# Router logits from the transposed residual, with mean and deviation applied to the eight logits

### Which function is being tuned?

```python
x = x + recurrence(layernorm(x))
x = x + cross_attention(layernorm(x), ctx_768)
x = x + ffn(layernorm(x))

def layernorm(x): return (x - mean(x)) / sqrt(var(x) + 1e-5)

def ffn(xt, Wg, bg, W1, b1, W2, b2):          # xt: 800 x 256
    logits = xt @ Wg + bg                     # 800 x 8
    gate_vals, exp_idx = top_k(softmax(logits), 2)
    gate_vals = gate_vals / sum(gate_vals)
    # capacity 240 rows for each expert; a row's place is its order within the expert
    h = gelu(rows_of_expert @ W1 + b1)        # 240 x 1024
    ye = h @ W2 + b2                          # 240 x 256
    return gate-weighted sum of each token's two rows of ye
```

### Which lines change?

- The transposes and the logits products take the residual itself, `x_sb`. VectorE subtracts the mean times the column sums of the router's weights (`wsum`, made once by TensorE with a matrix of ones) and then scales by the deviation and adds the bias: two operations for each batch in place of one.
- Batch 7's transposes go to `bank[5]` and ahead of batch 6's logits; VectorE takes batch 7's residual and statistics ahead of batch 6's normalization; batch 7's normalization moves behind `hot`.
- The casts of the constants `lm_b`, `one_b`, `tokq[:, 0]` move from VectorE to ScalarE, ahead of the attention; the high parts of the normalized rows move from GpSimd to ScalarE.
- `KW_TAIL` goes from (4, 6, 22, 6, 20, 20, 8) to (0, 4, 2, 20, 0, 20, 8).
- Expert 0's rows are made one half of the features after the other, each half in banks of its own, and copied out half by half. Denominators and reciprocals of the gates move behind the one-hots of expert 0, and `kept` is made once for all experts.

```diff
-KW_START, KW_TURN, KW_TAIL = 45, (2, 0, 3, 1), (4, 6, 22, 6, 20, 20, 8)
+KW_START, KW_TURN, KW_TAIL = 45, (2, 0, 3, 1), (0, 4, 2, 20, 0, 20, 8)
...
+        def turn3_bank(b):
+
+            return bank[5] if b == B - 1 else bank[2 + b % 2]
...
-                pool.wait_ge(xn_ready, 2 * B + b + 1)
-                pool.tensor_copy(xn_hi[:, b, :], xn_sb[:, b, :]).then_inc(xn_hi_ready, 1)
                 pool.wait_ge(xn_hi_ready, b + 1)
...
+            def rows_high(b):
+
+                act.wait_ge(xn_ready, 2 * B + b + 1)
+                act.activation(xn_hi[:, b, :], xn_sb[:, b, :], ACT.Copy).then_inc(xn_hi_ready, 1)
...
+            act.wait_ge(ld_cst, 16)
+            act.activation(lm_b[:, :], cst[0:S, C_LM:C_LM + S], ACT.Copy)
+            act.activation(one_b[:, :], cst[0:S, C_ONE:C_ONE + S], ACT.Copy)
+            act.activation(tokq[:, 0, :], cst[0:S, C_TOKH:C_TOKH + KB], ACT.Copy)
+            act.activation(rows_b[:, :], cst[0:S, C_ROW:C_ROW + P], ACT.Copy).then_inc(consts_ready, 1)
...
                 if b >= 2:
                     turn3_evac(b - 2)
+                    rows_high(b - 2)
...
-                else:
+                elif b < B - 1:
                     pe.wait_ge(lg_ready, b - 1)
-                pe.wait_ge(xn_ready, 2 * B + b + 1)
+                pe.wait_ge(x3_ready, b + 1)
                 for k in range(KD):
-                    mm = pe.transpose(bank[2 + b % 2][:, k * S:(k + 1) * S], xn_sb[:, b, k * P:(k + 1) * P],
+                    mm = pe.transpose(turn3_bank(b)[:, k * S:(k + 1) * S], x_sb[:, b, k * P:(k + 1) * P],
                                       ident[0:S, 0:S])
...
+            turn3(B - 1)
             logits(B - 2)
             keep_clock(KW_TAIL[2], 4)
-            turn3(B - 1)
+            logits(B - 1)
             keep_clock(KW_TAIL[3], 4)
-            logits(B - 1)
             keep_clock(KW_TAIL[4], 4)
...
+            for k in range(KD):
+                for b in range(B):
+                    pe.wait_ge(xn_split, b + 1)
+                    pe.wait_ge(hot0_ready, b + 1)
+                    for part, src in (((6, xn_hi), (7, xn_lo)), ((2, xn_hi), (3, xn_lo)))[k]:
+                        mm = pe.matmul(bank[part][:, 0:CAP], src[:, b, k * P:(k + 1) * P],
+                                       hot0[0:S, b, :], start=b == 0, stop=b == B - 1, skip_group_check=True)
+                mm.then_inc((pe_xe0, pe_xeT)[k], 1)
...
-                dve.tensor_tensor(lg[:, b, :], bank[2 + b % 2][0:S, c:c + E], bg_sb[:, :],
-                                  ALU.add).then_inc(lg_ready, 1)
...
+                link(dve.scalar_tensor_tensor(lgu[:, b, :], wsum[:, :], mv[:, b, 0:1], turn3_bank(b)[0:S, c:c + E],
+                                              ALU.mult, ALU.add))
+                dve.wait_ge(rstd_ready, 2 * B + b + 1)
+                dve.scalar_tensor_tensor(lg[:, b, :], lgu[:, b, :], rstd[:, b:b + 1], bg_sb[:, :],
+                                         ALU.mult, ALU.add).then_inc(lg_ready, 1)
...
-            ln_scale(2, B - 2)
             logits_out(B - 4)
             x3_evac(B - 1)
+            ln_scale(2, B - 2)
             best(B - 4)
             logits_out(B - 3)
-            ln_scale(2, B - 1)
             best(B - 3)
...
-            dve.wait_ge(e2_ready, 1)
-            link(dve.tensor_scalar(den[:, :], e2[:, :], 1.0, None, ALU.add))
-            dve.reciprocal(gate[:, 0:B], den[:, :]).then_inc(gate0_ready, 1)
+            ln_scale(2, B - 1)
...
+            dve.wait_ge(e2_ready, 1)
+            link(dve.tensor_scalar(den[:, :], e2[:, :], 1.0, None, ALU.add))
+            dve.reciprocal(gate[:, 0:B], den[:, :]).then_inc(gate0_ready, 1)
             rows_of(1, E)
```

More of the change, by code:

```diff
@@ L117, in layer_kernel @@
         warm = sb("warm", [P, 5])
+        wsum = sb("wsum", [S, E])
+        lgu = sb("lgu", [S, B, E])
+        lm_b = sb("lm_b", [S, S], BF16)
+        one_b = sb("one_b", [S, S], BF16)
+        tokq = sb("tokq", [S, NQ, KB], BF16)
+        rows_b = sb("rows_b", [S, P], BF16)
         with ExitStack() as early:
@@ L140, in layer_kernel @@
         rows_sb = fb("rows_sb", [PE_DIM + 2, R_ALL])
-        stk = fb("stk", [3 * STK, S + D])
-        stk_r = fb("stk_r", [3 * STK, S + D], F32R)
         wl = fb("wl", [P, 5, KD, D])
@@ L170, in layer_kernel @@
         qT = fb("qT", [P, 2, T])
+        with ExitStack() as late:
+            stk = sb("stk", [3 * STK, S + D], F32, late)
+            stk_r = sb("stk_r", [3 * STK, S + D], F32R, late)
         probs = fb("probs", [S, 2, CP])
@@ L208, in layer_kernel @@
         hoth = sb("hoth", [S, E, 2, KB], BF16)
-        tokq = sb("tokq", [S, NQ, KB], BF16)
         rhs = sb("rhs", [S, NQ, NH, KB], BF16)
         hotl = sb("hotl", [S, KB, P], BF16)
-        rows_b = sb("rows_b", [S, P], BF16)
-        lm_b = sb("lm_b", [S, S], BF16)
-        one_b = sb("one_b", [S, S], BF16)
         slot_gate = sb("slot_gate", [HR, NH])
@@ L271, in layer_kernel @@
             sem(n) for n in ("xn_hi_ready", "xn_split", "hot0_ready", "map_read"))
-        rows_b_ready = sem("rows_b_ready")
+        consts_ready = sem("consts_ready")
+        pe_wsum = sem("pe_wsum")
         gate0_ready, gate_parts, hoth_ready = sem("gate0_ready"), sem("gate_parts"), sem("hoth_ready")
@@ L278, in layer_kernel @@
         pe_xeT, xe_hi, xe_lo = sem("pe_xeT"), sem("xe_hi"), sem("xe_lo")
+        pe_xe0, xe0_hi, xe0_lo = sem("pe_xe0"), sem("xe0_hi"), sem("xe0_lo")
         pe_hid, hid_ready, hid_hi_ready, hid_lo_ready = (
@@ L406, in _ @@
             pool.tensor_scalar(aeh[:, :], ae[:, :], 0.5, None, ALU.mult).then_inc(halves_ready, 1)
-            pool.memset(probs[:, :, C:CP], 0.0).then_inc(pad_ready, 1)
             for i, w in enumerate((L_GA, L_GX)):
@@ L428, in _ @@
                 rstd_of(1, b)
+            pool.wait_ge(pe_x2, 4)
+            pool.memset(probs[:, :, C:CP], 0.0).then_inc(pad_ready, 1)
             def split_rows(b):
-                pool.wait_ge(xn_ready, 2 * B + b + 1)
-                pool.tensor_copy(xn_hi[:, b, :], xn_sb[:, b, :]).then_inc(xn_hi_ready, 1)
                 pool.wait_ge(xn_hi_ready, b + 1)
@@ L439, in _ @@
                 rstd_of(2, b)
-                if b >= 2:
+                if 2 <= b < B - 2:
                     split_rows(b - 2)
-            split_rows(B - 2)
-            split_rows(B - 1)
+            for b in range(B - 4, B):
+                split_rows(b)
             pool.wait_ge(gate0_ready, 1)
@@ L512, in turn3_evac @@
                 act.activation(xnT[:, :, row_tok(b)],
-                               bank[2 + b % 2][:, 0:KD * S].rearrange("p (k t) -> p k t", k=KD),
+                               turn3_bank(b)[:, 0:KD * S].rearrange("p (k t) -> p k t", k=KD),
                                ACT.Copy).then_inc(turn3_ready, 1)
+            def rows_high(b):
+                act.wait_ge(xn_ready, 2 * B + b + 1)
+                act.activation(xn_hi[:, b, :], xn_sb[:, b, :], ACT.Copy).then_inc(xn_hi_ready, 1)
             def w_high(u, parts=1, part=0):
@@ L652, in _ @@
                     turn3_evac(b - 2)
+                    rows_high(b - 2)
             turn3_evac(B - 2)
-            act.wait_ge(ld_cst, 16)
-            act.wait_ge(pe_x3, B)
-            act.activation(rows_b[:, :], cst[0:S, C_ROW:C_ROW + P], ACT.Copy).then_inc(rows_b_ready, 1)
             turn3_evac(B - 1)
+            rows_high(B - 2)
             w_high(2, 4, 3)
@@ L660, in _ @@
             act.activation(e2[:, :], dlog[:, :], ACT.Exp).then_inc(e2_ready, 1)
+            rows_high(B - 1)
             load_table(4, ACT.Gelu_apprx_tanh)
             def xe_high(e):
+                if e == 0:
+                    act.wait_ge(pe_xe0, 1)
+                    act.activation(xeT_hi[0][:, 0, :], bank[6][:, 0:CAP], ACT.Copy).then_inc(xe0_hi, 1)
+                    act.wait_ge(pe_xeT, 1)
+                    act.activation(xeT_hi[0][:, 1, :], bank[2][:, 0:CAP], ACT.Copy).then_inc(xe_hi, 1)
+                    return
                 act.wait_ge(pe_xeT, e + 1)
@@ L910, in logits @@
                 for k in range(KD):
-                    mm = pe.matmul(bank[2 + b % 2][0:S, c:c + E], xnT[:, k, row_tok(b)], wg_sb[:, k, :],
+                    mm = pe.matmul(turn3_bank(b)[0:S, c:c + E], xnT[:, k, row_tok(b)], wg_sb[:, k, :],
                                    start=k == 0, stop=k == KD - 1)
                 mm.then_inc(pe_logits, 1)
+                if b == 0:
+                    pe.wait_ge(ld_cst, 16)
+                    for k in range(KD):
+                        mm = pe.matmul(bank[2][0:S, c + E:c + 2 * E], cst[:, C_ONE:C_ONE + S], wg_sb[:, k, :],
+                                       start=k == 0, stop=k == KD - 1)
+                    mm.then_inc(pe_wsum, 1)
             q_products(0)
@@ L938, in _ @@
             keep_clock(KW_TAIL[1], 4)
+            turn3(B - 1)
             logits(B - 2)
             keep_clock(KW_TAIL[2], 4)
-            turn3(B - 1)
+            logits(B - 1)
             keep_clock(KW_TAIL[3], 4)
```

(42 more changed lines are left out.)

### What did one profiled run look like?

One profiled execution on the slowest core, in us unless ns is written; L12 is line 12 of the kernel. 1 busy time (PEld: TensorE's weight loads), 2 busy tenths in 40 slices (PEclk: granted clock), 3 DMA queues, 4 the chain that ended last, 5 costly groups with the idle time before them and its releaser, 6 DMA issues.

```text
span 207.6 us, 3946 instructions
## 1 busy us (share of the span) xinstructions
PE 187.2 (90%) x1473; PEld 174.2 (84%) x1473; DVE 143.0 (69%) x309; ACT 116.4 (56%) x211; POOL 94.8 (46%) x116
## 2 busy tenths in 40 slices
PE   8399999998999998698899899999999999999920
PEld 8189997986777887598889899999999999999910
DVE  1566958989646787679956398888696877765200
ACT  2384976614636446123235689979595959693000
POOL 1476103763202454672108788816651626071560
PEclk9757999999999999969978999999999999999995
DMA  5999997677500073040052359996949272222422
GB/s 121 303 424 419 247 217 172 149 239 284 213 3 0 0 238 125 2 130 31 0 182 66 90 185 339 332 341 234 264 129 344 45 211 26 27 24 25 44 30 24
DMA packets 9480, 32.58 MB, mean 157 GB/s; under 512 B 1554, under 2 KB 5538, under 8 KB 7044
## 3 DMA queue, kind: packets, MB, share of 16 engines
q1 hardware_dynamic: 6170, 28.46, 42.4%
q0 software_dynamic: 2976, 3.69, 10.1%
q10 hardware_dynamic: 315, 0.17, 0.4%
HBM read 28.47 MB, written 3.85 MB: 156 GB/s over the span
## 4 chain that ended last, share of the span: by engine, by line
PE 58%; DVE 16%; DMA 7%; POOL 7%; issue 5%; ACT 4%; SPq 0%; POOLq 0%; DVEq 0%; ACTq 0%
PE bank L724 12%; PE bank L726 12%; PE bank L725 12%; PE bank L860 4%; DMA x_sb<-in_x_dram 4%; POOL rstd L380 2%; DMA xn_all<-xn_dram,get_idx 2%; PE bank L880 2%; DMA out_dram<-y_sb,put_idx 2%; DVE xh L1152 2%; DVE xn_all L1050 2%; PE bank L717 2%; POOL out_dram L474 2%; PE bank L979 1%; DVE hotl L1311 1%
## 5 line engine op out<-in xcount | busy, mean ns | idle before, releaser
L474 POOL DMA_INDIRECT out_dram<-y_sb,put_idx x16 | 32.2, 2010 | 37.0 <-DMA out_dram<-y_sb,put_idx 23.7
L1058 DVE TENSOR_TENSOR w_lo<-raw,w_hi 128x2048 fp32r<-128x2048 f32 (+1 forms) x22 | 37.0, 1704 | 6.5 <-ACT w_hi L524 6.4
L724 PE MATMUL bank<-xeT_hi,w_hi 128*128 128x240 f32 x128 | 36.6, 286 | 0.6 <-ACT xeT_hi L666 0.6
L724 PE MATMUL bank<-w_hi,hid_hi 128*120 128x256 f32 x128 | 35.9, 281 | 0.0
L726 PE MATMUL bank<-xeT_hi,w_lo 128*128 128x240 f32 x128 | 35.9, 281 | 0.0
L726 PE MATMUL bank<-w_hi,hid_lo 128*120 128x256 f32 x128 | 35.9, 280 | 0.0
L725 PE MATMUL bank<-w_lo,hid_hi 128*120 128x256 f32 x128 | 35.9, 280 | 0.0
L725 PE MATMUL bank<-xeT_lo,w_hi 128*128 128x240 f32 x128 | 35.9, 280 | 0.0
L524 ACT ACTIVATE w_hi<-raw 128x2048 fp32r<-128x2048 f32 (+1 forms) x22 | 31.1, 1441 | 2.0 <-PE bank L726 2.0
L674 ACT ACTIVATE hid<-bank,vec 128x240 f32<-128x240 f32 x64 | 24.7, 458 | 7.9 <-PE bank L726 7.6
L724 PEld LDWEIGHTS bank<-xeT_hi,w_hi 128*128 128x128 f32 x128 | 25.0, 196 | 0.7 <-ACT xeT_hi L666 0.7
(11 more groups left out here) (188 smaller groups left out, 406.1 us busy)
## 6 DMA issues: line engine op xcount, KB each, us to landing
raw<-in_w_dram SPq DMA_DIRECT2D x16, 1024.0 KB, 7.1
yT<-in_y_turned_dram SPq DMA_DIRECT2D x1, 2896.0 KB, 19.7
yr<-in_y_rows_dram SPq DMA_DIRECT2D x1, 2200.7 KB
b_sb<-in_b_dram SPq DMA_DIRECT2D x1, 960.0 KB
wa<-in_w_att_dram SPq DMA_DIRECT2D x1, 899.0 KB, 10.8
out_dram<-x_sb SPq DMA_DIRECT2D x2, 400.0 KB
xn_dram<-xn_all SPq DMA_DIRECT2D x2, 400.0 KB
wl<-in_w_lru_dram SPq DMA_DIRECT2D x3, 256.0 KB, 8.5
```

The costliest lines, as they stand in the source:

```text
L474: pool.indirect_dma_start(out, bass.IndirectOffsetOnAxis(ap=put_idx[:, h:h + 1], axis=0), y_sb[:, e % 2, j, :], None, bounds_check=OUT_ROW ...
L724: pe.matmul(dst, a[0], b[0], start=first, stop=False, **kw)
L1058: ins = dve.tensor_tensor(lo[:, cols], raw[u % RAW][:, cols], hi[:, cols].bitcast(F32), ALU.subtract)
```

### What were the times without the change?

| | before |
|---|---|
| time, median of 3 runs | 211.18 us (209.72 to 211.56) |
| profiled execution | 209.48 us, span 207.6 us |
| mean granted TensorE clock | 0.947 |
| busy share: TensorE / VectorE / ScalarE / GpSimd | 90% / 69% / 56% / 46% |
| chain that ended last: TensorE / VectorE / DMA / GpSimd / ScalarE | 58% / 16% / 7% / 7% / 4% |

### Faster or slower?

The edit cost 2.0% of the run time.

| | before | after |
|---|---|---|
| time, median of 6 runs | 209.93 us (209.72 to 211.56) | 216.94 us (213.36 to 217.55) |
| ratio of times | | 1.0203, 95% interval 1.0135 to 1.0271 |
| profiled execution, span | 209.48 us, 207.6 us | 213.36 us, 211.6 us |
| mean granted TensorE clock | 0.947 | 0.940 |
| chain that ended last: TensorE / VectorE | 58% / 16% | 51% / 19% |

The kernel is slower.

The account below looks back on a forecast made before the run. The prediction took the serial, mostly VectorE path from the attention loop to the first expert's gather to bound the kernel. Savings of 3.5 us less 1.9 us of costs gave 1.6 us, hence 209.6 us, range 207.7 to 211.6.

Parts of the forecast that it names:

- what it brings the gather forward: Serial path from attention loop to expert 0's gather: the change is worth the gather's advance, 3.5 less 1.9, net 1.6 us.
- The second operation on the logits: VectorE's path through the loop: one more dependent operation per batch, 0.19 us each, 1.5 us lost for eight.
- The savings before the choice: VectorE before the choice of experts: removed waits and casts, and batch 7's normalization moved later, bring 3.5 us.
- Behind the one-hots: After the choice of experts: formerly hidden denominators and reciprocals return to the path, two operations, 0.4 us lost.
- The warming matmuls: TensorE before expert 0: matmuls fall from 86 to 54; clock already 0.68 between 90 and 95 us, loss taken as small.
- way to the slower side: Expert 0's products: clock stays 0.68, map's products 2 us late, deviation waits keep 1.6 us; 213.2 us, over 1% slower 0.11.
- the gather sets the end: Expert 0's first rows: TensorE idles 0.96 us for them, then is the chain nearly without a gap to the last scatters.

### Why was the prediction wrong?

A time of 209.6 us was forecast, 1.6 us faster; the change is 2.0% slower (1.0135 to 1.0271), and its gather gets its indices 4.00 us later than before.

**The step that failed: the sum began behind the attention loop.** It was reckoned as "what it brings the gather forward", from rows behind 82 us and the loop's turn. The diff also moves a line of GpSimd that fills four padding columns of `probs` from the start of the kernel, where it ran at 13.8 us, to behind the last deviation of the second normalization; the prediction had no term for it. ScalarE waits for that fill ahead of a 1.9 us split and the first exponentials. It idled 2.56 us, and the whole loop began about 2 us late. The moved fill also has a wait of its own; with the same wait but two deviations earlier it ran at 50.92 us instead of 53.72, so the queue held it and not that wait. This is the main cause of the slowdown: put into the kernel before alone, the move made it 1.37% slower (0.65 to 2.10), and with the fill two deviations earlier the changed kernel was 0.86% slower than the kernel before (0.22 to 1.50) and no longer 2.03% (the two intervals just overlap). The fill itself takes 0.10 us; its place in the queue is what costs.

**The second operation on the logits: right in kind, too small.** It was priced at 0.19 us a batch. The last three turns of the loop, from one batch's residual to the next one's, are longer by about 0.65 us each (3.62 to 4.26 in the last). With GpSimd's subtraction held back until the logits were written the turn measured 3.86 us, so 0.24 us of that is left for the operation itself.

**A move that was taken for free: the high parts to ScalarE.** The other 0.40 us of the turn came from it. GpSimd no longer makes the cast for the high parts, so its subtraction for the low parts starts together with VectorE's normalization, which then took 0.81 us instead of 0.46. Held back only behind the normalization the subtraction stopped the next operation, 0.66 us for eight elements a token, and the turn stayed at 4.31. The Trainium skill, page "SBUF — State Buffer", section "Who interferes with whom", says that VectorE and GpSimd share one pair of ports under an exclusive lock, that a VectorE operation with two inputs in SBUF contends with a GpSimd operation that reads SBUF, and that the order of issue decides which of them blocks. The trace agrees for the operation on the logits, which reads two tensors from SBUF: 0.23 us apart from the subtraction, 0.66 us when it started 0.08 us behind it. The normalization reads one tensor; that it is held up too is what this case measured.

**The savings before the choice: there, and smaller.** The removed waits and casts and batch 7's normalization were put at 3.5 us, and four of the eight second operations, at 0.19 us, lie in the same stretch, so 2.7 us were forecast. From batch 6's residual to the one-hot of the choices it is 1.92 us (8.79 to 6.87). The waits and casts named did go. Of the missing 0.8 us, 0.52 are in one operation: the second one on batch 6's logits takes 0.78 us to the next operation's start, 0.26 for batch 5, beside three of GpSimd's subtractions in a row. That these hold it up is read from the times; no run moved them.

**Behind the one-hots: 0.4 us forecast, 0.96 measured.** Denominators and reciprocals took 0.32 us on the path (101.39 to 101.71). The computation of expert 0's row numbers lost another 0.40 beside GpSimd's subtraction for batch 7 (0.61 us from its start to the next operation, 0.21 before). VectorE also idles 0.28 us for the counts of the choices, which come 0.90 us behind the one-hot (97.21 to 98.11) and came 0.70 behind it before (94.16 to 94.86); TensorE counted them while its clock was 0.50.

**The warming matmuls: not the cause.** With the old numbers put back the changed kernel was 2.47% slower than the kernel before, against 2.03%. The clock was taken too lightly all the same. In the traces it fell behind stretches in which TensorE had idled, but how long it had idled does not tell when: the 1.7 us of idle time for the late fill were followed by 3 us at 0.50 in two of three profiles, and 2.58 us of waiting for the choices in one kernel, but also 1.29 us with the old warming matmuls, by products for expert 0's rows at 0.21 us instead of 0.11, for which VectorE then waited 2 us. The prediction's way to the slower side had that price, 2 us, but hung it on the smaller number of warming matmuls; it also had VectorE still waiting for both deviations, and those waits are gone. That its 213.2 us lies close to the change's fastest execution, 213.36, is luck.

**What was left of the gain.** With the fill early and the subtraction behind the logits the kernel took 1.0050 of the time before (0.9959 to 1.0141), so the forecast 1.6 us did not appear without these two faults either. In that profile the loop is 1.23 us longer than before, the choice of experts 1.93 shorter, the way from the one-hot to the map's operand 0.97 longer.

**Right:** the gather sets the end before and after (TensorE idles 0.96 and 0.86 us for it), and what the path ahead of it loses shows in the span: 4.00 us in its indices, 4.0 us in the span. It is not the whole span in every run: with the late fill alone in the kernel before the indices came 3.20 us later and the span was 4.6 us longer.

**Open:** about 0.7 us of the profiled difference is there already ahead of the loop (50.70 against 50.03 us at ScalarE's operation before the split); in the six profiles of the changed kernel and its variants it is 0.15 to 0.69 us, and what makes it is not shown. Of the change only the fastest execution was profiled, so what made others up to 4 us longer is not shown either.

### What carries over to other kernels?

Cost every moved line of a diff by its place in its engine's queue and by who waits for it, not by its duration: here 0.10 us of fill cost 2 us or more because it stood behind an unrelated chain. Work given from GpSimd to another engine changes when the rest of GpSimd's work runs, and so which VectorE operation it stops; look at what stands beside the critical operation once the queue is shorter. In a loop bound by one chain of dependent operations, each addition counts once a turn.

### What did the runs show that was not expected?

- A VectorE operation on 100x8 elements took 0.66 us beside GpSimd's subtraction on 100x256, and 0.23 us apart from it. The subtraction took 0.72 or 0.73 us in both cases.
- The same idle time did not always cost the clock: after 1.67 us it stayed at 1.00 in the change's profile, and after 1.68 us it stood at 0.50 for three microseconds in the kernel before with the late fill.
- The stretch behind the gather had two lengths. In five of the eight profiles TensorE idled 0.84 to 1.12 us for the first gathered rows, and the next expert's rows were transposed 3.28 to 3.30 us behind them. In the other three it idled 2.36 to 2.55 us, the clock behind that was 0.60 to 0.66, and the next rows came after 4.83 to 4.85 us. With the early fill TensorE idled the longer time after the clock had been 1.00 from 107.5 to 115 us; in the change's profile, with the shorter idle time, it was 0.68 and 0.64 from 110 to 115 us.
